# First attention on 64-row tiles, with part of the packing on TensorE and the maxima split on GpSimd

## The edit

- **Layout.** A stack now takes 64 rows for each head: 8 dimensions by 8 slots, six slots for the products of parts, two for the extras (decay, ones, maxima). The even head of a pair lies in rows 0 to 63, the odd head in rows 64 to 127. `q_both` and `q_of_par` are gone, and so are all multiplications by 0/1 columns.
- **Two heads abreast.** A unit of `a_scores` and `a_scores_t` is now a pair: one product from rows 0 to 63 into one bank, one from rows 64 to 127 into the next. The causal mask is now the stationary operand, in 64 rows, with a 64x64 identity moving; each half of a diagonal tile of each head has its own product. Units of the scores: 22, of the transposed scores: 20. The last section (j = 2) of two pairs shares one bank and one exponential.
- **Packing.** Pairs 0 and 1 are packed by TensorE: a selection matrix (`pick`, made by GpSimd from the identity) times `part`, four products for each of four banks, which ScalarE copies to `qS` and `kS` (`a_place`). The other pairs come by DMA, 12 packings and 4 for decay rows, all from SP, to every eighth partition. `keep_warm(35)` becomes `keep_warm(16)`.
- **Loads.** Positions are made by GpSimd (`iota`), so only five columns of the angle and decay tables are loaded; the identity has its own load ahead of the other matrices. Before the packing only layer 0's attention weights are issued; rope and qkscale follow the packing, each of the three other weight batches follows a piece of maxima. GpSimd's fills cover only what is read.
- **Maxima.** `a_max_parts` moves from VectorE to GpSimd, in front of the rotation tables; there are six pieces instead of five, the last two of one pair. One decay cast moves from VectorE to ScalarE, the load of the exponential table from behind the values' copy to ahead of the placements.
- **Order.** One table `ATT` of due times replaces `core_order` and the slot lists, for all three engines.

```diff
-Q_PARTS, K_PARTS = (2, 1, 0, 0, 0, 1), (0, 0, 0, 1, 2, 1)
+Q_PARTS, K_PARTS = (0, 0, 0, 1, 1, 2), (0, 1, 2, 0, 1, 0)
+SLOTS = 8
+EXTRA_Q, EXTRA_K = 6, 7
...
+S_UNITS = []
+for pair in range(PAIRS):
+    if pair in (0, 1, 6, 7):
+        S_UNITS += [((pair, 1, 0),), ((pair, 2, 0), (pair, 0, 384)), ((pair, 3, 0),)]
+    else:
+        S_UNITS += [((pair, 3, 0),), ((pair, 2, 0), (pair, 0, 384))]
+        if pair % 2:
+            S_UNITS += [((pair - 1, 1, 0), (pair, 1, 256))]
+S_FIRST_PACKED = 3 * PICKED
...
+ST_UNITS = ((0, (0,)), (0, (1, 3)), (1, (0,)), (1, (1, 3)), (None, (2,)))
+MAX_PIECES = [(0, 1), (1, 1), (2, 2), (4, 2), (6, 1), (7, 1)]
...
+def core_steps(*names):
+
+    return [(name, n) for _, name, n in sorted((k, name, n) for name in names for n, k in enumerate(ATT[name]))]
...
+        def pack(queue, side, p3):
+            queue.wait_ge((a_hi, a_mid, a_lo)[p3], side + 1)
+            for slot in (n for n in range(len(Q_PARTS)) if (Q_PARTS, K_PARTS)[side][n] == p3):
+                queue.dma_start((qP, kP)[side][slot:P:SLOTS, :, :], part[:, side, p3, :]).then_inc(a_packed, 16)
...
+            load_attention(0)
...
+            pack(sp, 0, 0)
+            pack(sp, 0, 1)
+            pack(sp, 1, 0)
+            pack(sp, 0, 2)
+            pack(sp, 1, 1)
             sp.wait_ge(dec_steps, 5)
+            for side, dst, slot in ((0, qP, EXTRA_Q), (1, kP, EXTRA_K)):
+                for par in range(2):
+                    top = 3 * PAIRS * (2 * side + par)
+                    sp.dma_start(dst[extra_rows(par, slot, 0), :, :],
+                                 dec_part[top:top + 3 * PAIRS, 2, :]).then_inc(a_packed, 16)
+            pack(sp, 1, 2)
+            sp.dma_start(rope[:], d["rope"]).then_inc(rope_in, 16)
+            sp.dma_start(qkscale[:], d["qkscale"]).then_inc(rope_in, 16)
             for i, (first, n) in enumerate(MAX_PIECES):
                 sp.wait_ge(a_maxT_sb, i + 1)
...
+                if i == 0:
+                    load_mlp(0)
                 if i == 1:
-                    load_mlp(LAYERS - 1)
+                    load_attention(1)
+                if i == 2:
+                    load_mlp(1)
...
+            for i in range(len(MAX_PIECES)):
+                for step in range(4):
+                    a_max_parts(i, step)
+
+            pool.wait_ge(rope_in, 32)
...
+            act.preload_act_table_set(LOG_EXP)
...
+            def a_place(n):
+                side, pair = PICKS[n]
+                act.wait_ge(a_picked, n + 1)
+                act.copy(operand(side, pair), ps[:, n, :]).then_inc(a_placed, 1)
...
+            keep_warm(16)
+            pe.wait_ge(picks_made, N_PICKS)
+            def a_pick(n):
+                side, pair = PICKS[n]
+                bank = ps[:, n, :]
...
+                for p3, made in ((0, a_hi), (1, a_mid)):
+                    pe.wait_ge(made, side + 1)
+                    pe.matmul(bank, pick[:, side, p3, pair, :], part[:, side, p3, :], start=(p3 == 0), stop=False,
+                              skip_group_check=True)
+            def a_pick_rest(n):
...
+                pe.wait_ge(dec_steps, 5)
+                pe.matmul(bank, pick_dec[:, side, pair, :], dec_part[:, 2, :], start=False, stop=False, skip_group_check=True)
+                pe.wait_ge(a_lo, side + 1)
+                pe.matmul(bank, pick[:, side, 2, pair, :], part[:, side, 2, :], start=False, stop=True,
+                          skip_group_check=True).then_inc(a_picked, 1)
...
+            def a_scores(u):
...
+                if u == S_FIRST_PACKED:
+                    pe.wait_ge(a_packed, N_PACKED)
...
+                banks = [ps[:, n % S_BANKS, :] for n in slots]
+                for k, (pair, t, off) in enumerate(S_UNITS[u]):
+                    for par, rows in enumerate((rows_of(0), rows_of(1))):
+                        if k == 0 and slots[par] >= S_BANKS:
+                            pe.wait_ge(a_max, S_MAXIMA[slots[par] - S_BANKS])
+                        pe.matmul(banks[par][:, off:off + P * (t + 1)], operand(0, pair)[rows, P * t:P * t + P],
+                                  operand(1, pair)[rows, 0:P * (t + 1)], start=(k == 0), stop=False, skip_group_check=True)
+                for k, (pair, t, off) in enumerate(S_UNITS[u]):
+                    for h in range(2):
+                        for par, rows in enumerate((rows_of(0), rows_of(1))):
+                            own = off + P * t + WIN * h
+                            last = pe.matmul(banks[par][:, own:own + WIN], causal[rows, h, 1, :], ident_b[rows, rows],
+                                             start=False, stop=True, skip_group_check=True)
+                            if k == len(S_UNITS[u]) - 1 and h == 1:
+                                last.then_inc(a_s, 1)
```

More of the change, by code:

```diff
@@ L76 @@
-MAX_COPY, OUT_COPY = (0, 0, 9, 16, 28), (17, 30, 41, 48)
-MAX_PARTS, NORMALIZE = ((4, 4, 4, 5), (9, 9, 9, 10), (19, 19, 19, 20), (29, 29, 29, 30), (39, 39, 39, 39)), (40, 40, 40, 40)
-def core_order():
-    work = [(S_PACE * n + S_LATER[n // S_GROUP], ("scores", n, 0)) for n in range(len(S_SLOTS))]
-    for g in range(GROUPS):
-        work += [(ST_START[g] + ST_PACE * n, ("scores_t", ST_UNITS * g + n, 0)) for n in range(ST_UNITS)]
-        work += [(ST_START[g] + VALUES_AT[j], ("values", g, j)) for j in (0, 1, 3, 2)]
-        work += [(TURN_OUT[g], ("out", g, 0))]
-    work += [(TURN_MAX[i], ("max", i, 0)) for i in range(len(MAX_PIECES))]
-    return [what for _, what in sorted(work, key=lambda w: w[0])]
@@ L91 @@
-CORE = core_order()
-MISC = [what[:2] for what in CORE if what[0] in ("max", "out")]
+PICKED = 2
+PICKS = [(side, pair) for pair in range(PICKED) for side in range(2)]
+S_UNITS = []
[7 more added lines that the diff above has]
+S_FIRST_PACKED = 3 * PICKED
@@ new lines @@
+JOINED = [len(unit) == 2 and unit[0][0] != unit[1][0] for unit in S_UNITS]
+S_REDUCES = [1 if JOINED[n // 2] else len(S_UNITS[n // 2]) for n in range(2 * len(S_UNITS))]
+S_MAXIMA = [sum(S_REDUCES[:n + 1]) for n in range(len(S_REDUCES))]
+ST_UNITS = ((0, (0,)), (0, (1, 3)), (1, (0,)), (1, (1, 3)), (None, (2,)))
+VALUES_ORDER = (0, 1, 3, 2)
+EXP_BEFORE = {0: 6, 1: 8, 3: 8, 2: 10}
+MAX_PIECES = [(0, 1), (1, 1), (2, 2), (4, 2), (6, 1), (7, 1)]
+S_BANKS, ST_BANK0, ST_BANKS, PV_BANK, MISC_BANK = 3, 3, 3, 6, 7
@@ L98, with rows_of, last_maximum @@
+def core_steps(*names):
+    return [(name, n) for _, name, n in sorted((k, name, n) for name in names for n, k in enumerate(ATT[name]))]
+MISC = core_steps("turn_max", "out")
+def rows_of(par):
+    return slice(WIN * par, WIN * par + WIN)
+def last_maximum(pair):
+    return max(S_MAXIMA[2 * n + 1] for n, unit in enumerate(S_UNITS) if pair in [one[0] for one in unit])
 HALF = TOK // 2
@@ new lines, in _ @@
+            pool.wait_ge(ident_in, 16)
+            for side, p3, slots in ((0, 0, slice(0, 3)), (0, 1, slice(3, 5)), (0, 2, slice(5, 6)),
+                                    (1, 0, slice(0, 4, 3)), (1, 0, slice(5, 6)), (1, 1, slice(1, 5, 3)), (1, 2, slice(2, 3))):
+                for pair in range(PICKED):
+                    into = pick[:, side, p3, pair, :].rearrange("p (b z) -> p b z", z=SLOTS)[:, :, slots]
+                    source = ident[:, pair:P:PAIRS].unsqueeze(2).broadcast_to([P, P // SLOTS, into.shape[2]])
+                    pool.tensor_copy(into, source).then_inc(picks_made, 1)
```

411 lines of the change are left out of this document (212 added, 199 removed).

## The computation

```python
x = x + attention_1(layernorm(x))        # the part that the change is about
x = x + ffn(layernorm(x))                # two layers: local attention + gated MLP, left alone

def attention_1(x):                      # x: 512 tokens, 128 wide; 16 heads of 8
    q, k, v = split(x @ Wqkv.T)
    q, k = rotate(q), rotate(k)          # angle = position * frequency * sigmoid(gate of the head)
    scores = q @ k.T / sqrt(8)           # 512 x 512 in each head
    scores += -(|i - j| / exp(log_xi)) * sigmoid(e_gate)
    scores = where(j <= i, scores, -inf)
    return (softmax(scores) @ v) @ Wo.T
```

## The kernel as it stood

| what | us |
|---|---|
| median of three runs (196.81 to 197.6) | 197.17 |
| the profiled execution itself | 197.32 |
| span of its slowest core (core 1) | 195.5 |
| spans of the other cores | 193.2 to 195.3 |
| first score product starts | 32.80 |
| last normalization of the first attention ends | 80.28 |

### Its profile

One profiled execution on the slowest core, in us unless ns is written; L12 is line 12 of the kernel. 1 busy time (PEld: TensorE's weight loads), 2 busy tenths in 40 slices (PEclk: granted clock), 3 DMA queues, 4 the chain that ended last, 5 costly groups with the idle time before them and its releaser, 6 DMA issues.

```text
span 195.5 us, 4035 instructions; the slowest of 8 cores (193.2 to 195.5 us)
## 1 busy us (share of the span) xinstructions
PE 173.0 (88%) x1568; PEld 119.4 (61%) x1568; DVE 130.4 (67%) x295; ACT 121.6 (62%) x233; POOL 44.5 (23%) x52
## 2 busy tenths in 40 slices
PE   7679902779999999899989999999998999999994
PEld 7448901436465545685856577655776557767882
DVE  6599503999997202208989977789686896877032
ACT  2283405729367877265577657987697676796363
POOL 4000780001900000003910580006800059000000
PEclk9999995899999999999999999999999999999999
DMA  5999980003000000000300003000040000300000
GB/s 108 282 289 278 190 158 22 2 1 112 3 5 3 3 3 0 0 3 0 82 27 3 2 3 82 3 0 3 0 110 3 3 0 0 83 4 30 0 0 27
DMA packets 6928, 9.42 MB, mean 48 GB/s; under 512 B 1156, under 2 KB 4926, under 8 KB 6910
## 3 DMA queue, kind: packets, MB, share of 16 engines
q1 hardware_dynamic: 6766, 8.78, 17.8%
q0 software_dynamic: 144, 0.39, 1.1%
HBM read 5.32 MB, written 0.26 MB: 29 GB/s over the span
## 4 chain that ended last, share of the span: by engine, by line
PE 56%; DVE 17%; ACT 12%; DMA 7%; SPq 3%; issue 3%; DVEq 0%; ACTq 0%
PE ps L967 7%; PE ps L1204 7%; PE ps L1076 5%; PE ps L1059 5%; DMA pT<-dec_part 4%; PE ps L1138 4%; PE ps L1160 4%; DVE negm L824 4%; PE ps L1018 4%; PE ps L984 3%; SPq L420 3%; DMA angle_in<-in_angle 3%; PE ps L1184 3%; PE ps L1190 2%; PE ps L1061 2%
## 5 line engine op out<-in xcount | busy, mean ns | idle before, releaser
L536 POOL TENSOR_TENSOR pT<-pT 128x512 f32<-128x512 f32 x16 | 20.3, 1271 | 83.0 <-DVE pT L932 78.3
L984 PEld LDWEIGHTS ps<-mean_w 128*128 128x128 f32 x208 | 26.6, 201 | 3.4 <-issue 2.2
L984 PE MATMUL ps<-mean_w 128*128 128x128 f32 x208 | 27.3, 286 | 1.0 <-POOL eps L508 1.0
L626 ACT ACTIVATE pT<-ps 128x512 f32<-128x512 f32 (+1 forms) x48 | 22.6, 524 | 7.8 <-PE ps L1061 7.2
L1018 PE MATMUL ps<-kP,qP 108*128 108x384 bf16 (+2 forms) x64 | 17.5, 323 | 9.3 <-DVE qP L425 7.9
L967 PE MATMUL ps<-mats,pT 128*128 128x128 f32 x160 | 25.1, 281 | 0.2 <-DVE pT L884 0.2
L967 PEld LDWEIGHTS ps<-mats,pT 128*128 128x128 f32 x160 | 17.6, 140 | 8.9 <-DVE pT L884 2.5
L824 DVE TENSOR_REDUCE negm<-ps 128x1 f32<-128x512 f32 (+2 forms) x48 | 21.5, 504 | 2.3 <-PE ps L1020 2.3
L1204 PE MATMUL ps<-wqkv,hT 128*128 128x512 f32 x32 | 17.1, 620 | 1.5 <-ACT hT L651 1.0
L1018 PEld LDWEIGHTS ps<-kP,qP 108*128 108x128 bf16 x64 | 6.6, 104 | 16.8 <-issue 9.4
L1059 PE MATMUL ps<-qP,kP 111*128 111x384 bf16 (+2 forms) x64 | 16.0, 301 | 0.0
(11 more groups left out here) (145 smaller groups left out, 344.3 us busy)
## 6 DMA issues: line engine op xcount, KB each, us to landing
v_cross<-v_own SPq DMA_DIRECT2D x6, 260.0 KB, 3.5
wqkv<-in_wqkv SPq DMA_DIRECT2D x2, 512.0 KB
w<-in_w SPq DMA_DIRECT2D x2, 341.0 KB
pT<-part SPq DMA_DIRECT2D x5, 128.0 KB, 5.9
rope<-in_rope SPq DMA_DIRECT2D x1, 512.0 KB
wqkv<-in_wqkv SPq DMA_DIRECT2D x2, 256.0 KB
wo<-in_wo SPq DMA_DIRECT2D x2, 256.0 KB
kP<-part SPq DMA_DIRECT2D x4, 128.0 KB, 7.2
```

The source lines that it names most:

```text
L536: pool.tensor_tensor(r[:, u, :], t1[:, u % 2, :], t2[:, u % 2, :], ALU.add).then_inc(f_rope, 1)
L626: act.activation(pT[:, g % 2, head, col:col + w], ps[:, ST_BANK0 + m % ST_BANKS, 0:w], ACT.Exp).then_inc(a_exp, 1)
L984: pe.matmul(ps[:, bank, 0:P], mean_w[:], mean_w[:], start=True, stop=True)
```

## Forecast, written ahead of the run

TensorE was taken to bound the attention before, a DMA wait the preparation, VectorE's chain the new attention. From 197.32 us, 11.4 in the front and 4.3 in the attention came off: 181.6 us, own range 179.5 to 184.5, wider range 177.0 to 187.0.

## Timing with the edit

Run time went down by 5.1%.

The changed kernel takes 186.81 us (median of 4 runs, 186.17 to 187.89) where the kernel before took 196.99 beside it: a ratio of 0.949, 95% interval 0.944 to 0.954, so 5.1% faster. The forecast was 181.6, and 5.2 us of its gain are missing. The profiled execution took 186.8 us for a span of 185.2 (core 7), so 1.6 us lie around the span. An execution can fall into a slower state, with the cores of one die at a lower clock and a time some per cent longer; the medians here include such executions, the ratios leave them out.

The account below looks back on a forecast made before the run.

Parts of the forecast that it names:

- rival A: Before pair 2: packed rows still land 8.6 us after issue, pair 2 starts 4.9 late, 185.6 us in all; chance 0.16.
- step (a): Preparation: small angle loads land 2.7 us after issue, angle chain keeps its length, rotation moves 2.0 to 2.1 us earlier.
- Steps (b) to (d): Preparation after xn: one cast of 0.41 us less, 16 warming products instead of 35, table load and placements; first score at 21.4.
- (e): Packed pairs by DMA: last issue about 25, landing 28.2, no stall expected at pair 2, up to 4.9 us possible.
- VectorE's chain: Attention from first score at 22.0 for VectorE: maxima and waits, last maximum at 53.3, later than TensorE's sum allows.
- The waits for scores: VectorE waiting for TensorE: 1.8 us from having one slot in hand, 4.5 from finding TensorE busy.
- the maxima themselves: VectorE's maximum passes in the attention, 0.60 us for 512 columns with 0.08 of overlap: 25.0 us in all.
- the list of signs: What would show the forecast right or wrong; wrong if, among others, the clock fell where it did not before; no size.
- The first transposed scores: Attention: maxima of pair 0 end at 25.5, then split 1.0, turn and copy 1.1, 3.0 to the first product: 30.6.
- From the last maximum to the end: Attention's end: split 1.0, turn 0.5, copy 0.6, DMA 3.0, product 0.4, exponentials 3.1, then 2.8: from 53.3 to 64.6.
- rival B: Attention: VectorE's waits are small (under 3 us), TensorE's sum decides, end at 61, 178.0 us in all; chance 0.15.
- Rivals C and D: Attention: halves don't overlap, 2.0 a pair, 193 us, chance 0.05; or weight loads wait, 4.1 a pair, 220 us, chance 0.04.

Follow-up runs that it names:

- half-array run: Changed kernel plus spare products on rows 0 to 63 alone, behind score units 1 to 7 and before the first transposed unit: 184.55 us, ratio 0.937.
- first experiment: Changed kernel plus full-height spare products, two behind each of score units 1 to 7, three before the first transposed unit: 185.43 us, ratio 0.943.
- combined version: Changed kernel plus quiet GpSimd, angle loads issued by ScalarE, rope and qkscale later, spare products on rows 0 to 63 alone: 184.94 us, ratio 0.941.

## Afterwards

### Why the prediction was right, and where it missed

The time lies in the stated range (177.0 to 187.0), at its upper edge, and outside the forecast's own range (179.5 to 184.5). That it lies inside is partly luck: the same kernel timed again had 187.32. It lies nearest to rival A's 185.6, whose cause, late packed rows, did not occur. Core 7 splits the 5.2 us into three terms of the sum.

**The front: 1.4 us late (22.81 for 21.4), nearly all of it in step (a).** The 64 KB load was taken as the measure for the small angle loads (2.7 us). The first took 2.56, but the second 3.58, and it landed at 5.71, 0.8 late; on the eight cores the gate starts at 4.95 to 6.06. And the angle chain was taken at its old length although the same edit put 23 fills and copies on GpSimd beside it; 5.3 us from load to xn's end became 5.84. The experiment with GpSimd quiet shows this second part. Steps (b) to (d) kept their lengths: 9.26 us from xn to the lowest part of k for a forecast 9.3, and 2.0 from there to the first score for 1.8. (e) was right: no wait for packed rows, pair 2 starts at 29.27 for a forecast 28.7.

**VectorE's chain: 2.1 us too long (33.96 from first score to last maximum, forecast 31.9).** The waits for scores sum to 6.3 behind the first maximum, which is what the forecast had (1.8 + 4.5). The step that failed is the other term: the maxima themselves, put at 25.0, took 26.9. The forecast let each pass start 0.08 before the last one's end, as in an unbroken run of six in the earlier trace rows, but every wait breaks the run and that overlap is lost: two passes of 512 between two waits take 1.29, not 1.20. And 0.4 is a group's normalization among the maxima (51.48 to 52.05), which stood in no term.

That the waits agree is luck, since the forecast's reason for them was not theirs. With the clock held this stretch is 50.01 + 2.61 − 22.45 = 30.2, with waits of 3.0 and maxima of 26.4. So the lower clock cost 3.8 here, 3.3 of it in waits, and at full clock the forecast's waits were 3.3 too large. The clock stood in the list of signs, with no price. The first pairs were known to keep TensorE less busy than before, since the forecast itself had 3.2 us of maxima a pair against 0.9 of products.

In the kernel before this stretch takes 30.6 (32.80 to 63.43), with waits of 1.5, and what follows takes 16.9. So up to the last maximum VectorE sets the pace in both kernels as long as the clock holds, though the prediction called TensorE what everything waits for; the heads abreast shorten what follows, by 3.8 us, and on core 7 the longer stretch ahead of it took 3.3 of them back.

The first transposed scores, forecast for 30.6, started at 33.07: 1.4 of the difference is the late front, 1.1 the steps between.

**From the last maximum to the end: 1.7 us too long (13.04, forecast 11.3).** The forecast let the split, the turn, the transfer and the last exponentials follow one another. The chain shows something else: after the split (1.1, forecast 1.0) and the turn, TensorE works from 58.3 to 67.8 through units and values blocks that stand behind this turn in its own order, with short waits for ScalarE and none for DMA. It is 13.03 to 13.05 on every core, in the execution with the clock held as well. By the chain this is the length of TensorE's backlog, as rival B had it, and not the transfer; no run changed that backlog.

The misses cancel when the clock holds: 43.2 us of attention forecast, 43.2 measured on core 7 of the half-array run (up to 43.9 on its other cores). That number was right by errors of 1.7 us, too long up to the last maximum and too short behind it.

Pairs of heads cost 0.28 + 0.35 + 0.17 = 0.80 us at full clock (512; 384 with 128; 256), masks included, for the forecast's 0.9. Rivals C and D fell: the two products of a pair start within 0.01 us of each other and take 0.22 together for 512 columns (50.99 to 51.21), and 0.63 against 1.40 at one clock settles it. Rival A fell: no DMA wait at pair 2. Rival B was half right: the waits are 3.0 to 3.7 once the clock holds, where it had under 3, and the end is TensorE's backlog; but its end at 61 was 4.7 too early even then. The split on GpSimd was no term of its own and is worth up to 1.9. The selection products carry 6.9 us of the result. That nearly all of the gain on the slowest core is in the front (10.0 of 10.5) was not foreseen.

What stays open: why TensorE had half its clock for 58 to 78 us, most of them full work, with its score products on one half of the array, while a few products on the same half kept it at 1.00 elsewhere; what sets off the 0.81, and to what the 2.7 us around the span of the first experiment belong.

### What to carry to other kernels

When a change makes TensorE's share of a stretch smaller, price its clock: read the granted clock there per core, and ask what the work costs at half of it and whether it then becomes the bound; a few spare products in the gaps gave 1.1 to 2.3 us here. Spare products ahead of the attention gave nothing in the kernel before, where the low stretch cost 0.3 us. Such products are work too: see that they end before the data they bridge to, and read the clock again with them in. Fills and copies moved to an idle GpSimd slowed VectorE beside them, so put them where VectorE is not the chain. Count an overlap between passes only where no wait will break their run. Where one engine executes in a written order, the end after the last input is the length of what stands behind that input in the order, not the latency of the input's own steps.

### What the hardware showed beyond that

- The granted clock has a value between its levels: 0.81 on all cores at 16 to 18 us of the combined version. Four cores had it for 4 us, the other four for 15; in two other runs only two cores of a die had it.
- TensorE was busy 20.00 of 20 us at a granted clock of 0.50, and had that clock for 58 us on three cores and for 75 us or more on five, with every score product on one half of the array.
- Of two loads of 12 and 8 bytes a partition at the kernel's start, the second took 2.8 to 3.9 us to land (3.58 on core 7), longer than 64 KB did (2.7), and the first 2.2 to 2.6.
- VectorE's passes beside GpSimd's fills and copies: 0.43 became 0.48 to 0.71, and the first one 0.68 or even 1.05 for 0.55.
